# Patch embedding of a small vision transformer: three patch buffers, and the squares summed by TensorE alone

## Chip, core and metric

The kernel runs on one NeuronCore of a Trainium2 chip, as one program. The metric is the device time of one execution in microseconds (us); lower is better. A TensorE matmul in float32 shows in the trace as two records, so 18 matmul instructions are "x36" in a row.

## What is computed

64 images of 3 x 96 x 96 are cut into 36 patches each and embedded; the 37 tokens per image then pass two transformer layers (attention and a ternary feed-forward; attention and 16 experts of which each token takes two). The change lies in the embedding alone:

```python
x = jnp.transpose(img.reshape(b, C, HP, P, HP, P), (0, 2, 4, 3, 5, 1)).reshape(b, HP, HP, 768)
x = layernorm(x, ln1_g, ln1_b)                  # over the 768 values of a patch
x = jnp.einsum('bhwp,pd->bhwd', x, W) + bias    # 768 -> 256
x = layernorm(x, ln2_g, ln2_b)
x = x.reshape(b, 36, 256) + pe[None]            # and a class token in front
```

The kernel never normalises the 768 values. It folds the gain and the mean into the weights (`wc`, with one more column of ones that gives the sum of a patch), and needs the sum of the squares of each patch for the variance.

## The kernel before, in words

Three phases follow each other with a barrier between them: `setup_embed` (this one), `tower` (both layers), `experts`. The 2304 patches are six blocks of 384 (`EBLOCKS = 6`), three row blocks of 128 each (`J = 3`); a patch's 768 values are six groups of 128 on the partitions (`KF = 6`). Two contexts `a` and `b` take the blocks in turn over three rounds `it`: block 0 is a's first, block 1 b's first, and so on to block 5. Each context has one patch buffer `x`, one buffer `xx` for the squares, `z` and `tok`.

For one block the work goes like this. SP loads the patches (L514, 1152 KB). TensorE makes the products, 18 matmuls of 257 columns (L577), into three PSUM banks. ACT squares the six groups (L550). POOL adds the last three groups of squares to the first three (L609, `pair`). TensorE sums what is left over the partitions with a column of ones, 9 matmuls of one column (L584, the sums). They signal `prod_mm`; by that DVE starts the variance (L647 to L655), POOL raises it to the power -1/2 (L614), DVE makes `z` and its statistics (L662 to L675), POOL takes the second power, DVE normalises (L681, L685), POOL adds the positions (L623) and SP stores the tokens (L534) in pieces.

Each engine runs its list in program order:

- SP: the weights of the embedding, the patches of blocks 0 and 1, eight tables (`mid_loads`, L521), then `fill_dram` (L373 to L378): a strided load of the relative position table `rel_rev` and four writes. In round 0 it then waits for `prod_mm` of a and of b and loads blocks 2 and 3, stores the small tables (`store_small`, behind DVE's splitting of `rel_rev`), and only then the tokens of the round, 27 transfers. The loads of the next round follow them.
- ACT: the squares of block 0, 36 loads of tables and weights of the later phases (`late_loads`, L554), the squares of block 1, then of each further block.
- TensorE: products and sums of block 0, products of block 1, one small matmul for the ternary scale (L596), then a wait for DVE's `wq_step` (L428), the sums of block 1, and products and sums of each further block.
- POOL: the pair sum of block 0; then for each block two powers, the pair sum of the next block, and the addition of the positions.
- DVE: for each block the steps above; after block 1 the small tables and a part of the ternary weights (`ternary`), after blocks 3 and 5 further parts.

The products of a block wait for the patches (`x_loaded`) and until `z` of the same context's block before has been read out of PSUM (`z_done`).

Of the kernel before, what the change touches and what calls it, by code (L numbers as in the profile page):

```python
# [26 lines left out]
ALU = mybir.AluOpType  # L27
ACT = mybir.ActivationFunctionType
AX = mybir.AxisListType

P = 128
# [4 lines left out]
D = 256  # L36
FP = C * PATCH * PATCH
KF = FP // P
# [10 lines left out]
CTX = 2  # L49
# [6 lines left out]
EB = J * P  # L56
EBLOCKS = B * NP // EB
EITERS = EBLOCKS // CTX
POSITIONS = 3
NPAIR = NI // 2  # L60
HT = H * T
# [245 lines left out]
def setup_embed(nc, ctx, sem, d, k, h0, xn_d, tags_d, weighted_d):  # L307
    def sb(name, shape, dt=F32):
        return ctx.enter_context(nc.sbuf_tensor(name, shape, dt))

    wp = sb("wp", [P, KF, D])
    wc = sb("wc", [P, KF, D + 1])
# [68 lines left out]
    def store_small(sp):  # L381

        sp.wait_ge(cls_done, 1)
        sp.dma_start(h0[0:B * T, :].rearrange("(b t) n -> b t n", t=T)[:, 0, :], cls[:, :]).then_inc(filled, 16)

        for i in range(3):
            sp.wait_ge(rel_split, (1, 3, 5)[i])
            sp.dma_start(k.attn[1].bias[T * i:T * i + T, :, :], rel_part[i][:, :, :]).then_inc(split_out, 16)
# [89 lines left out]
    cs = []  # L478
    for s in range(CTX):
        c = Bag()  # L480
        c.s = s
        c.x = sb(f"x{s}", [P, KF, EB])
        c.xx = sb(f"xx{s}", [P, KF, EB])
        c.z = sb(f"z{s}", [P, J, D])
        c.tok = sb(f"tok{s}", [P, J, D])
        c.mean, c.var, c.rstd = (sb(f"{n}{s}", [P, J]) for n in ("e_mean", "e_var", "e_rstd"))
        c.st, c.mv = sb(f"e_st{s}", [P, J, 6]), sb(f"e_mv{s}", [P, J, 2])
        c.x_loaded, c.squared, c.prod_mm = sem(f"x_loaded{s}"), sem(f"squared{s}"), sem(f"prod_mm{s}")
        c.norm, c.powers, c.stored = sem(f"e_norm{s}"), sem(f"e_powers{s}"), sem(f"stored{s}")
        c.paired = sem(f"paired{s}")  # L490
        c.z_done, c.tok_done = sem(f"z_done{s}"), sem(f"tok_done{s}")
        cs.append(c)
    ps = k.ps
    NORM = 9

    def pieces(block, j):

# [11 lines left out]
    with nc.Block() as block:  # L509
        @block.sync  # L510
        def _(sp):
            def load(c, it):
                block = it * CTX + c.s
                sp.dma_start(c.x[:, :, :], d.x[:, EB * block:EB * (block + 1)]  # L514
                             .rearrange("(k p) n -> p k n", p=P)).then_inc(c.x_loaded, 16)

            start_loads(sp)
            for c in cs:
                load(c, 0)
            for dst, src in mid_loads:  # L520
                sp.dma_start(dst, src).then_inc(mid_loaded, 16)  # L521
            fill_dram(sp)

            def body(it, last, between=lambda: None):
                for c in cs:
                    if not last:
                        sp.wait_ge(c.prod_mm, it + 1)
                        load(c, it + 1)
                between()
                for c in cs:  # L530
                    sp.wait_ge(c.tok_done, it + 1)
                    for j in range(J):
                        for row, n, at in pieces(it * CTX + c.s, j):
                            sp.dma_start(h0[at:at + n, :], c.tok[row:row + n, j, :]).then_inc(c.stored, 16)  # L534

            body(0, False, lambda: store_small(sp))
            for it in range(1, EITERS - 1):
                body(it, False)
            body(EITERS - 1, True)
            for c in cs:  # L540
                sp.wait_ge(c.stored, 16 * stores(c, EITERS))
            sp.wait_ge(filled, 16 * 5)
            sp.wait_ge(split_out, 16 * 3)

        @block.scalar
        def _(a):
            def square(c, it):
                a.wait_ge(c.x_loaded, it * 16 + 16)
                for i in range(KF):
                    a.activation(c.xx[:, i, :], c.x[:, i, :], ACT.Square).then_inc(c.squared, 1)  # L550

            square(cs[0], 0)
            for dst, src in late_loads:
                a.dma_start(dst, src).then_inc(late_loaded, 16)  # L554
            square(cs[1], 0)
            for it in range(1, EITERS):
                for c in cs:
                    square(c, it)
            a.wait_ge(late_loaded, 16 * len(late_loads))
            a.copy(k.attn[0].bias[:, :, :], causal[:, :, :])  # L560
            a.copy(k.ident3[:, :], ident3[:, :])
            a.copy(k.route.upto_bf[:, :], k.route.upto[:, :])
            for l in range(2):
                a.mul(k.attn[l].qb[:, :], k.attn[l].qb[:, :], DH ** -0.5).then_inc(q_scaled, 1)
                for f in range(2):
                    a.activation(k.attn[l].vbm[:, f, :], k.feat_mask[:, f, :], ACT.Copy,
                                 scale=k.attn[l].vb[:, f:f + 1])

        @block.tensor
        def _(t):  # L570
            def products(c, it, first):
                t.wait_ge(c.x_loaded, it * 16 + 16)
                if not first:
                    t.wait_ge(c.z_done, it)
                for j in range(J):
                    for i in range(KF):
                        t.matmul(ps[0:P, 4 * c.s + j, 0:D + 1], c.x[:, i, P * j:P * j + P], wc[:, i, :],  # L577
                                 start=(i == 0), stop=(i == KF - 1))

            def sum_squares(c, it):  # L580
                t.wait_ge(c.paired, it + 1)
                for j in range(J):
                    for i in range(KF // 2):
                        mm = t.matmul(ps[0:P, 4 * c.s + 3, j:j + 1], c.xx[:, i, P * j:P * j + P],  # L584
                                      k.ones[:, 0:1], start=(i == 0), stop=(i == KF // 2 - 1))
                mm.then_inc(c.prod_mm, 1)

            start_tensor(t)
            t.wait_ge(centred, 1)
            t.wait_ge(gained, KF + 1)  # L590
            products(cs[0], 0, True)
            sum_squares(cs[0], 0)
            products(cs[1], 0, True)
            t.wait_ge(centred, 2)
            t.wait_ge(wsum_done, 2)
            t.matmul(k.ps[:, 7, 0:2], k.ones[:, :], wsum[:, :], start=True, stop=True).then_inc(wsum_mm, 1)  # L596
            t.wait_ge(wq_step, 1)
            sum_squares(cs[1], 0)
            for it in range(1, EITERS):
                for c in cs:  # L600
                    products(c, it, False)
                    sum_squares(c, it)

        @block.gpsimd
        def _(g):
            def pair(c, it, first):

                g.wait_ge(c.squared, it * KF + KF)
                g.tensor_tensor(c.xx[:, 0:KF // 2, :], c.xx[:, 0:KF // 2, :], c.xx[:, KF // 2:KF, :], ALU.add)\  # L609
                    .then_inc(c.paired, 1)  # L610

            def power(c, it, n):
                g.wait_ge(c.norm, it * NORM + (4, 7)[n])
                g.tensor_tensor(c.rstd[:, :], c.var[:, :], k.half[0:P, :], ALU.pow).then_inc(c.powers, 1)  # L614

            def block_steps(c, it, first, then):
                power(c, it, 0)
                power(c, it, 1)
                then()
                g.wait_ge(c.norm, it * NORM + 9)  # L620
                if not first:
                    g.wait_ge(c.stored, 16 * stores(c, it))
                g.tensor_tensor(c.tok[:, :, :], c.z[:, :, :], pos[:, (it * CTX + c.s) % POSITIONS, :, :], ALU.add)\  # L623
                    .then_inc(c.tok_done, 1)

            a, b = cs
            start_gpsimd(g)
            pair(a, 0, True)
            g.wait_ge(pos_done, 1)
            block_steps(a, 0, True, lambda: pair(b, 0, True))  # L630
            block_steps(b, 0, True, lambda: pair(a, 1, False))
            reverse_rel(g)
            for it in range(1, EITERS - 1):
                block_steps(a, it, False, lambda: pair(b, it, False))
                block_steps(b, it, False, lambda: pair(a, it + 1, False))
            last = EITERS - 1
            block_steps(a, last, False, lambda: pair(b, last, False))
            block_steps(b, last, False, lambda: None)

        @block.vector  # L640
        def _(v):
# [15 lines left out]
            def project(c, it, first):  # L657
# [10 lines left out]
                st.then_inc(c.norm, 1)  # L668
                v.wait_ge(c.norm, it * NORM + 5)
                v.nop(nofuse=True)  # L670
# [1249 lines left out]
```

## Time and profile before

| | |
|---|---|
| three runs | 1112.47, 1114.75 (median), 1116.2 us |
| the profiled execution, its own time | 1111.69 us |
| its span in the trace | 1109.3 us |
| embedding phase, up to the first load of the tower | 119.92 us |
| TensorE busy over the span | 814.1 us (73%) |
| DVE, ACT, POOL busy over the span | 689.0, 453.0, 306.1 us |

All rows below are from the one profiled execution; times count from the start of its span. A row of the timeline gives start, length (from the first to the last of the merged instructions), engine, line, operation, what is written and read, the count and, in brackets, the idle time just ahead and what ended it. SPq is SP issuing DMAs, PEld TensorE loading weights. A row of the windows gives, for one stretch, its length, the busy time and count of each engine, then the granted TensorE clock as a share of full speed, the DMA engines' share and GB/s.

### The profile page before, as it was taken

How to read it: one execution, taken by the hardware profiler on the slowest of the kernel's cores; microseconds unless marked ns; L12 is line 12 of the kernel's file. 1: busy time of each engine (PE TensorE's matmuls, PEld its weight loads, DVE VectorE, ACT ScalarE, POOL GpSimd, SP SyncE). 2: the span in 40 equal slices, each digit the busy share in tenths (PEclk: the TensorE clock that was granted, in tenths of full speed). 3: DMA queues.
4: the chain of work that ended last, by engine and by line, in shares of the span. 5: the costliest groups of instructions: out<-in, count | busy, mean ns of one | idle time of the engine just before them, and what ended most of it. 6: DMA issues, size and time to landing. Idle time of an engine off the chain costs nothing. (4 is left out here: it accounts for less than half of the span.)

```text
span 1109.3 us, 18384 instructions
## 1 busy us (share of the span) xinstructions
PE 814.1 (73%) x6591; PEld 671.1 (60%) x6591; DVE 689.0 (62%) x1526; ACT 453.0 (41%) x1030; POOL 306.1 (28%) x374
## 2 busy tenths in 40 slices
PE   7576487379997379997379889448941899999940
PEld 6565266267766267766267767346731798999930
DVE  2678286978495977496877468886745333333315
ACT  1211244735544736554636544444420343444410
POOL 1344221020331010331010240106752454555410
PEclk9688599679999669999669889758965899999975
DMA  8641100000010000020000010000017894222217
GB/s 284 191 133 29 37 23 2 0 1 2 23 45 1 1 1 1 2 66 2 1 1 2 12 34 1 1 1 1 3 44 233 284 291 154 73 72 73 71 37 252
DMA packets 54774, 68.88 MB, mean 62 GB/s; under 512 B 9571, under 2 KB 46595, under 8 KB 54415
## 3 DMA queue, kind: packets, MB, share of 16 engines
q1 hardware_dynamic: 37468, 46.10, 13.0%
q0 software_dynamic: 6576, 13.79, 4.1%
q10 hardware_dynamic: 10642, 7.83, 2.3%
q8 instruction: 55, 0.90, 0.3%
q14 instruction: 33, 0.26, 0.1%
HBM read 50.69 MB, written 17.36 MB: 61 GB/s over the span
## 5 line engine op out<-in xcount | busy, mean ns | idle before, releaser
L1089 POOL TENSOR_TENSOR t_var<-t_mv,eps 99x3 f32<-99x3 f32 x32 | 6.2, 193 | 512.3 <-DVE t_mv L847 511.9
L1277 PE MATMUL ps<-t_xt,attn_w 128*128 128x296 f32 x384 | 109.7, 437 | 3.1 <-DVE t_region L855 3.1
L1617 PE MATMUL ps<-mxt,mw 128*128 128x128 f32 x832 | 103.1, 278 | 0.0
L1617 PEld LDWEIGHTS ps<-mxt,mw 128*128 128x128 f32 x832 | 98.8, 195 | 0.1
L1630 PE MATMUL ps<-ew,mht 128*128 x416 | 98.3, 380 | 0.7 <-ACT mht L1655 0.7
L1277 PEld LDWEIGHTS ps<-t_xt,attn_w 128*128 128x128 f32 x384 | 75.4, 202 | 30.5 <-issue 5.3
L1630 PEld LDWEIGHTS ps<-ew,mht 128*128 128x128 f32 x416 | 75.1, 190 | 9.0 <-issue 0.8
L1357 PEld LDWEIGHTS ps<-t_v,t_pt 111*64 111x64 f32 (+1 forms) x1536 | 71.2, 125 | 11.7 <-issue 6.1
L1357 PE MATMUL ps<-t_v,t_pt 111*64 111x51 f32 (+3 forms) x1536 | 76.9, 214 | 0.5
L1575 POOL DMA_INDIRECT weighted_d<-mo,to_rows x52 | 51.7, 995 | 91.3 <-ACT mo L1663 91.3
L1655 ACT ACTIVATE mht<-ps,tile_b 128x128 f32<-128x128 f32 x208 | 59.2, 368 | 43.0 <-PE ps L1617 43.0
L1190 ACT ACTIVATE t_pt<-ps 111x404 f32<-111x404 f32 (+1 forms) x128 | 47.0, 421 | 68.1 <-PE ps L1345 68.1
L1737 DVE COPY mw<-ew 128x1024 f32 x52 | 36.1, 694 | 55.3 <-issue 46.2
L1155 ACT ACTIVATE t_xh<-t_h,t_shift,t_rstd 99x256 f32<-99x256 f32 x72 | 38.0, 590 | 78.8 <-POOL t_shift L1096 78.8
L1751 DVE TENSOR_TENSOR mob<-ps,eb_all 128x256 f32<-128x256 f32 x52 | 22.1, 425 | 73.1 <-PE ps L1630 73.1
L885 DVE TENSOR_REDUCE t_mx<-ps 101x16 f32<-101x592 f32 x64 | 49.3, 770 | 19.7 <-PE ps L1332 19.4
L577 PE MATMUL ps<-wc,x 128*128 128x257 f32 x216 | 52.6, 405 | 11.2 <-DMA x<-in_x 11.2
L1345 PE MATMUL ps<-ident,t_sc 101*111 101x101 f32 x384 | 51.9, 272 | 10.3 <-DVE t_v L875 8.4
L1184 ACT ACTIVATE t_sc<-t_sc 101x592 f32<-101x592 f32 x64 | 43.7, 693 | 34.1 <-DVE t_sc L887 34.0
L1178 ACT ACTIVATE t_region<-ps,attn_vbm,feat_mask 128x296 f32<-128x296 f32 x96 | 49.2, 605 | 18.5 <-PE ps L1277 18.5
L1557 POOL DMA_INDIRECT mx<-xn_d,x_rows x52 | 50.5, 970 | 21.4 <-issue 15.2
L302 POOL DMA_INDIRECT tags_d<-tags,dest x48 | 47.9, 998 | 30.2 <-DVE dest L268 17.0
(218 smaller groups left out, 1762.3 us busy)
## 6 DMA issues: line engine op xcount, KB each, us to landing
ew<-in_W SPq DMA_DIRECT2D x32, 512.0 KB, 4.7
x<-in_x SPq DMA_DIRECT2D x6, 1152.0 KB, 8.3
t_h_in<-tokens_d SPq DMA_DIRECT2D x8, 297.0 KB
base_d<-t_qf SPq DMA_DIRECT2D x8, 297.0 KB
xn_d<-t_xh SPq DMA_DIRECT2D x8, 297.0 KB
base<-base_d SPq DMA_DIRECT2D x1, 2376.0 KB
ew<-weighted_d SPq DMA_DIRECT2D x8, 297.0 KB
ew<-weighted_d ACTq DMA_DIRECT2D x8, 297.0 KB
```

The lines of the kernel that those rows point to most:

```text
L302: g.indirect_dma_start(tags_d, bass.IndirectOffsetOnAxis(ap=r.dest[i][:, col:col + 1], axis=0), r.tags[:, col, i, :], None).then_inc(sig[" ...
L577: t.matmul(ps[0:P, 4 * c.s + j, 0:D + 1], c.x[:, i, P * j:P * j + P], wc[:, i, :], start=(i == 0), stop=(i == KF - 1))
L885: v.tensor_reduce(mx, scores, AX.X, ALU.max).then_inc(c.sem["row_max"], 1)
L1178: vr = a.activation(c.vr[:, f, :, r, :], c.ps[:, 2 + f, 0:NT].rearrange(images, i=NI), ACT.Identity, bias=k.attn[l].vbm[:, f, r:r + 1], sc ...
L1277: mm = t.matmul(c.ps[:, bank, 0:NT], w[:, which, i, P * f:P * f + P], c.xt[:, i, 0:NT], start=(i == 0), stop=(i == 1))
L1345: tr = t.transpose(c.ps[0:GK, 2 + g // 4, PR * (g % 4):PR * (g % 4 + 1)], c.sc2[0:PR, q % 2, group_col(g):group_col(g) + GK], k.ident[0:PR ...
L1357: mm = t.matmul(c.ps[64 * i:64 * i + m, 3, Y0 + DV * h:Y0 + DV * (h + n)], c.pt[:, g, 64 * i:64 * i + m], c.v[:, 2 * (q % NPAIR) + i, h:h ...
L1557: g.indirect_dma_start(xb[i % XB][:, :], None, xn_d, bass.IndirectOffsetOnAxis(ap=x_rows[:, i:i + 1], axis=0)).then_inc(x_in[i % XB], 16)
L1575: g.indirect_dma_start(weighted_d, bass.IndirectOffsetOnAxis(ap=to_rows[:, i:i + 1], axis=0), c.o[:, :], None).then_inc(c.o_out, 16)
L1617: mm = t.matmul(c.ps[:, 1, P * m:P * m + P], c.w1[:, f, P * m:P * m + P], c.xt[:, f, :], start=(f == 0), stop=(f == 1))
L1630: mm = t.matmul(c.ps[:, 3, 0:D], c.ht[:, f, :], ew2[:, bass.ds(e, 1), f, :].rearrange("p o n -> p (o n)"), start=(f == 0), stop=(f == EH / ...
L1655: h = a.activation(c.ht[:, m, :], c.ps[:, 1, P * m:P * m + P], ACT.Gelu, bias=tile_b1[:, m, i:i + 1])
```

## The change

- There are three patch buffers `x0` to `x2` that the blocks take in turn (block modulo 3) instead of one for each context; each has its own semaphore `patches_in`.
- Block 2 is loaded without a wait, behind the eight tables and ahead of `fill_dram`. Blocks 3 and 4 are loaded where blocks 2 and 3 were, block 5 where block 4 was.
- POOL's pair sums are gone. TensorE's sums wait for ACT's squares directly and take all six groups: 18 matmuls of one column for each block instead of 9.
- ACT's squares of a later round wait for the sums of the same context's block before, as `xx` is still one buffer for each context.

```diff
+XBUFS = 3
...
-        c.x = sb(f"x{s}", [P, KF, EB])
...
+    patches = [sb(f"x{n}", [P, KF, EB]) for n in range(XBUFS)]
+    patches_in = [sem(f"patches_in{n}") for n in range(XBUFS)]
+
+    def patches_of(eng, c, it):
+
+        block = it * CTX + c.s
+        eng.wait_ge(patches_in[block % XBUFS], 16 * (block // XBUFS + 1))
+        return patches[block % XBUFS]
...
-            for c in cs:
-                load(c, 0)
+            for block in range(CTX):
+                load(block)
             for dst, src in mid_loads:
                 sp.dma_start(dst, src).then_inc(mid_loaded, 16)
+            for block in range(CTX, XBUFS):
+                load(block)
             fill_dram(sp)
 
-            def body(it, last, between=lambda: None):
+            def body(it, between=lambda: None):
                 for c in cs:
-                    if not last:
+                    block = it * CTX + c.s + XBUFS
+                    if block < EBLOCKS:
                         sp.wait_ge(c.prod_mm, it + 1)
-                        load(c, it + 1)
+                        load(block)
...
             def square(c, it):
-                a.wait_ge(c.x_loaded, it * 16 + 16)
+                x = patches_of(a, c, it)
+                if it > 0:
+                    a.wait_ge(c.prod_mm, it)
...
             def sum_squares(c, it):
-                t.wait_ge(c.paired, it + 1)
+                t.wait_ge(c.squared, it * KF + KF)
                 for j in range(J):
-                    for i in range(KF // 2):
+                    for i in range(KF):
                         mm = t.matmul(ps[0:P, 4 * c.s + 3, j:j + 1], c.xx[:, i, P * j:P * j + P],
-                                      k.ones[:, 0:1], start=(i == 0), stop=(i == KF // 2 - 1))
+                                      k.ones[:, 0:1], start=(i == 0), stop=(i == KF - 1))
...
-            def pair(c, it, first):
-
-                g.wait_ge(c.squared, it * KF + KF)
-                g.tensor_tensor(c.xx[:, 0:KF // 2, :], c.xx[:, 0:KF // 2, :], c.xx[:, KF // 2:KF, :], ALU.add)\
-                    .then_inc(c.paired, 1)
```

SP, from the last of the eight tables to the loads of round 0; `x` is a patch block, `prod_mm0` the sums of context a. Before:

```order
L521 DMA ident<-in_ident 128x128
L373 DMA rel_rev<-in_relT 37x16x37 [waits rel_clear]
L375 DMA tokens_d<-zero 128x256 [waits zero_set]
L376 DMA xn_d<-zero 128x256
L377 DMA tags_d<-in_tags_init 16x7704
L378 DMA weighted_d<-zero 16x256
L514 DMA x<-in_x 128x6x384 [waits prod_mm0]
L514 DMA x<-in_x 128x6x384 [waits prod_mm1]
```

With the change:

```order
L527 DMA ident<-in_ident 128x128
L520 DMA x<-in_x 128x6x384
L374 DMA rel_rev<-in_relT 37x16x37 [waits rel_clear]
L376 DMA tokens_d<-zero 128x256 [waits zero_set]
L377 DMA xn_d<-zero 128x256
L378 DMA tags_d<-in_tags_init 16x7704
L379 DMA weighted_d<-zero 16x256
L520 DMA x<-in_x 128x6x384 [waits prod_mm0]
L520 DMA x<-in_x 128x6x384 [waits prod_mm1]
```

Block 2's load has moved from behind `fill_dram` and `prod_mm0` to ahead of it; the two waiting loads are now those of blocks 3 and 4.

TensorE, from the products of block 1 to the sums of block 2 (`wc,x` are products, `ones,xx` sums). Before:

```order
L577 MATMUL ps<-wc,x 128x257 [waits x_loaded1]
L577 MATMUL ps<-wc,x 128x257 x17
L596 MATMUL ps<-wsum,ones 128x2 [waits wsum_done,centred]
L584 MATMUL ps<-ones,xx 128x1 [waits paired1,wq_step]
L584 MATMUL ps<-ones,xx 128x1 x8
L577 MATMUL ps<-wc,x 128x257 [waits z_done0,x_loaded0]
L577 MATMUL ps<-wc,x 128x257 x17
L584 MATMUL ps<-ones,xx 128x1 [waits paired0]
L584 MATMUL ps<-ones,xx 128x1 x8
```

With the change:

```order
L587 MATMUL ps<-wc,x 128x257 [waits patches_in1]
L587 MATMUL ps<-wc,x 128x257 x17
L606 MATMUL ps<-wsum,ones 128x2 [waits wsum_done,centred]
L594 MATMUL ps<-ones,xx 128x1 [waits squared1,wq_step]
L594 MATMUL ps<-ones,xx 128x1 x17
L587 MATMUL ps<-wc,x 128x257 [waits z_done0,patches_in2]
L587 MATMUL ps<-wc,x 128x257 x17
L594 MATMUL ps<-ones,xx 128x1 [waits squared0]
L594 MATMUL ps<-ones,xx 128x1 x17
```

The order of products and sums is the same; the sums of a block have doubled and wait for ACT's squares instead of POOL.

## Rows read from the trace of the kernel before

**Rows 1.** Windows: the embedding phase, all engines.

```profile
0.00:119.90 119.90, 74.50 (x352) 64.46 (x352) 71.15 (x154) 18.69 (x46) 39.85 (x37) 0.82 0.48 151
```

**Rows 2.** Timeline of TensorE's weight loads, one for each matmul record.

```profile
15.98 7.70 PEld L577 LDWEIGHTS ps<-wc,x 128*128 128x128 f32 x36 [0.33 <-issue]
23.70 2.19 PEld L584 LDWEIGHTS ps<-ones,xx 128*128 128x128 f32 x18
25.81 7.70 PEld L577 LDWEIGHTS ps<-wc,x 128*128 128x128 f32 x36
...
40.13 3.92 PEld L584 LDWEIGHTS ps<-ones,xx 128*128 128x128 f32 x18 [6.19 <-issue]
49.95 9.29 PEld L577 LDWEIGHTS ps<-wc,x 128*128 128x128 f32 x36 [5.91 <-DMA x<-in_x]
...
61.38 7.69 PEld L577 LDWEIGHTS ps<-wc,x 128*128 128x128 f32 x36
71.28 2.08 PEld L584 LDWEIGHTS ps<-ones,xx 128*128 128x128 f32 x18 [2.20 <-POOL xx L609]
78.83 10.20 PEld L577 LDWEIGHTS ps<-wc,x 128*128 128x128 f32 x36 [5.47 <-DMA x<-in_x]
...
99.67 2.08 PEld L584 LDWEIGHTS ps<-ones,xx 128*128 128x128 f32 x18 [0.81 <-POOL xx L609]
```

**Rows 3.** Timeline of POOL: one of six pair sums, and the last addition of positions.

```profile
37.42 2.60 POOL L609 TENSOR_TENSOR xx<-xx 128x1152 f32<-128x1152 f32 x1
...
110.78 1.97 POOL L623 TENSOR_TENSOR tok<-z,pos 128x768 f32<-128x768 f32 x1 [2.17 <-DVE z L685]
```

**Rows 4.** Timeline of SP, issuing DMAs.

```profile
15.82 23.58 SPq L375 DMA_DIRECT2D tokens_d<-zero  x1
...
41.16 3.39 SPq L514 DMA_DIRECT2D x<-in_x  x2
...
61.33 11.79 SPq L534 DMA_DIRECT2D tokens_d<-tok  x27
73.16 0.98 SPq L514 DMA_DIRECT2D x<-in_x  x2
...
119.92 0.76 SPq L802 DMA_DIRECT2D t_h_in<-tokens_d  x2
```

**Rows 5.** Timeline of ACT: the squares of blocks 1, 4 and 5.

```profile
33.85 2.59 ACT L550 ACTIVATE xx<-x 128x384 f32<-128x384 f32 x6 [21.02 <-issue]
...
78.81 2.59 ACT L550 ACTIVATE xx<-x 128x384 f32<-128x384 f32 x6 [23.48 <-DMA x<-in_x]
81.62 2.59 ACT L550 ACTIVATE xx<-x 128x384 f32<-128x384 f32 x6 [0.22 <-DMA x<-in_x]
```

**Rows 6.** Windows: short stretches with the granted clock (third number from the end).

```profile
36.00:37.00 1.00, 0.00 (x0) 0.00 (x0) 0.86 (x7) 0.44 (x2) 0.41 (x1) 0.59 0.38 112
...
40.00:44.00 4.00, 3.84 (x18) 3.87 (x18) 1.77 (x4) 0.00 (x0) 1.82 (x2) 0.50 0.79 245
...
53.30:59.20 5.90, 5.90 (x29) 5.15 (x28) 1.49 (x3) 2.03 (x5) 4.31 (x3) 1.00 0.05 11
...
73.00:74.00 1.00, 0.45 (x5) 0.36 (x4) 0.50 (x3) 0.00 (x0) 0.90 (x1) 0.86 0.18 51
...
84.00:89.00 5.00, 5.00 (x24) 4.36 (x24) 4.93 (x8) 2.08 (x10) 2.75 (x2) 1.00 0.09 26
```

**Rows 7.** Timeline of DVE: the ternary scale, and first and last steps of two blocks.

```profile
36.41 0.15 DVE L428 TENSOR_SCALAR wsum<-ps 128x2 f32<-128x2 f32 x1
...
44.17 0.16 DVE L647 TENSOR_SCALAR e_mean<-ps 128x3 f32<-128x3 f32 x1 [2.37 <-PE ps L584]
...
50.96 0.96 DVE L685 TENSOR_TENSOR z<-z,g 128x768 f32<-128x768 f32 x1
...
101.88 0.16 DVE L647 TENSOR_SCALAR e_mean<-ps 128x3 f32<-128x3 f32 x1 [0.47 <-PE ps L584]
...
109.74 0.96 DVE L685 TENSOR_TENSOR z<-z,g 128x768 f32<-128x768 f32 x1
```

More of the change, by code:

```diff
@@ L487, in setup_embed @@
         c.st, c.mv = sb(f"e_st{s}", [P, J, 6]), sb(f"e_mv{s}", [P, J, 2])
-        c.x_loaded, c.squared, c.prod_mm = sem(f"x_loaded{s}"), sem(f"squared{s}"), sem(f"prod_mm{s}")
+        c.squared, c.prod_mm = sem(f"squared{s}"), sem(f"prod_mm{s}")
         c.norm, c.powers, c.stored = sem(f"e_norm{s}"), sem(f"e_powers{s}"), sem(f"stored{s}")
-        c.paired = sem(f"paired{s}")
         c.z_done, c.tok_done = sem(f"z_done{s}"), sem(f"tok_done{s}")
@@ L511, in _, with load @@
         def _(sp):
[L512 to L515, printed above, removed]
+            def load(block):
+                sp.dma_start(patches[block % XBUFS][:, :, :], d.x[:, EB * block:EB * (block + 1)]
+                             .rearrange("(k p) n -> p k n", p=P)).then_inc(patches_in[block % XBUFS], 16)
             start_loads(sp)
-            for c in cs:
-                load(c, 0)
+            for block in range(CTX):
+                load(block)
             for dst, src in mid_loads:
                 sp.dma_start(dst, src).then_inc(mid_loaded, 16)
+            for block in range(CTX, XBUFS):
+                load(block)
             fill_dram(sp)
-            def body(it, last, between=lambda: None):
+            def body(it, between=lambda: None):
                 for c in cs:
-                    if not last:
+                    block = it * CTX + c.s + XBUFS
+                    if block < EBLOCKS:
                         sp.wait_ge(c.prod_mm, it + 1)
-                        load(c, it + 1)
+                        load(block)
                 between()
@@ L534, in body @@
                             sp.dma_start(h0[at:at + n, :], c.tok[row:row + n, j, :]).then_inc(c.stored, 16)
[L536 to L539, printed above, removed]
+            body(0, lambda: store_small(sp))
+            for it in range(1, EITERS):
+                body(it)
             for c in cs:
@@ L547, in square @@
             def square(c, it):
-                a.wait_ge(c.x_loaded, it * 16 + 16)
+                x = patches_of(a, c, it)
+                if it > 0:
+                    a.wait_ge(c.prod_mm, it)
                 for i in range(KF):
-                    a.activation(c.xx[:, i, :], c.x[:, i, :], ACT.Square).then_inc(c.squared, 1)
+                    a.activation(c.xx[:, i, :], x[:, i, :], ACT.Square).then_inc(c.squared, 1)
             square(cs[0], 0)
@@ L571, in products @@
             def products(c, it, first):
-                t.wait_ge(c.x_loaded, it * 16 + 16)
+                x = patches_of(t, c, it)
                 if not first:
@@ L576, in products @@
                     for i in range(KF):
-                        t.matmul(ps[0:P, 4 * c.s + j, 0:D + 1], c.x[:, i, P * j:P * j + P], wc[:, i, :],
+                        t.matmul(ps[0:P, 4 * c.s + j, 0:D + 1], x[:, i, P * j:P * j + P], wc[:, i, :],
                                  start=(i == 0), stop=(i == KF - 1))
             def sum_squares(c, it):
-                t.wait_ge(c.paired, it + 1)
+                t.wait_ge(c.squared, it * KF + KF)
                 for j in range(J):
-                    for i in range(KF // 2):
+                    for i in range(KF):
                         mm = t.matmul(ps[0:P, 4 * c.s + 3, j:j + 1], c.xx[:, i, P * j:P * j + P],
-                                      k.ones[:, 0:1], start=(i == 0), stop=(i == KF // 2 - 1))
+                                      k.ones[:, 0:1], start=(i == 0), stop=(i == KF - 1))
                 mm.then_inc(c.prod_mm, 1)
@@ L614, in power, with block_steps @@
                 g.tensor_tensor(c.rstd[:, :], c.var[:, :], k.half[0:P, :], ALU.pow).then_inc(c.powers, 1)
-            def block_steps(c, it, first, then):
+            def block_steps(c, it, first):
                 power(c, it, 0)
                 power(c, it, 1)
-                then()
                 g.wait_ge(c.norm, it * NORM + 9)
@@ L624, in block_steps @@
                     .then_inc(c.tok_done, 1)
-            a, b = cs
             start_gpsimd(g)
-            pair(a, 0, True)
             g.wait_ge(pos_done, 1)
-            block_steps(a, 0, True, lambda: pair(b, 0, True))
-            block_steps(b, 0, True, lambda: pair(a, 1, False))
+            for c in cs:
+                block_steps(c, 0, True)
             reverse_rel(g)
[L633 to L638, printed above, removed]
+            for it in range(1, EITERS):
+                for c in cs:
+                    block_steps(c, it, False)
         @block.vector
```

## The prediction

> **What bounds the kernel now.** I read the windows by phase first: the embedding is its own phase, 119.9 us of the 1109.3, and ends at a barrier [rows 1]. The tower cannot load before 119.92 [rows 4], and nothing behind the barrier is touched, so the question is when this phase ends.
>
> Next, TensorE's own list [rows 2]. Products and sums run one behind the other from 15.98 to about 101.8, and the reader should look at the brackets: TensorE stood for 6.19 us ahead of 40.13, 5.91 ahead of 49.95, 2.20 ahead of 71.28, 5.47 ahead of 78.83 and 0.81 ahead of 99.67. Two waits are for patches, two for POOL's pair sum, and the one at 40.13 ends with POOL's pair sum of block 1, which ran from 37.42 to 40.02 [rows 3]. Behind the last sums only a fixed tail follows: DVE's chain, 101.88 to 110.70 [rows 7], POOL's addition to 112.75 [rows 3], the stores and the barrier to 119.92.
>
> Why the patches are late stands on SP's list [rows 4]. Block 2 was not held by its buffer, since the sums of block 0 ended at about 25.8 [rows 2]; SP itself sat 23.58 us in one DMA issue of `fill_dram` and reached the load only at 41.16. Blocks 4 and 5 were issued at 73.16, behind the 27 token stores.
>
> Last, the clock [rows 6], because the change gives TensorE more of its cheapest-looking work. The two levels are 1.00 (2.4 GHz) and 0.50 (1.2 GHz).
>
> **The change, part by part.**
>
> *Products and sums at full clock.* A block's products take 23.70 - 15.98 = 7.72 us and nine sums 25.81 - 23.70 = 2.11 [rows 2]. Eighteen sums take 4.22, so a block takes 11.94, and all six blocks carry 2.11 us more of TensorE's time, 12.7 in total, on the path.
>
> *The pair sums.* POOL's six additions of about 2.6 us go. What they cost is the wait of TensorE, not their length.
>
> *Block 2.* Its load moves ahead of the 23.58 us issue. It stands behind the eight tables on SP's queue; a block's transfer that follows another lands 81.62 - 78.81 = 2.8 us after it [rows 5], so even at a half share of the DMA engines it lands by the early thirties, before TensorE can use it. I cost this wait at nothing; what covers it is block 1, busy until about 40.
>
> *The chain at full clock.* Block 0: 15.98 + 11.94 = 27.92. Products of block 1 to 35.64. Its sums now wait for ACT's squares, done at 33.85 + 2.59 = 36.44 [rows 5], and for DVE's ternary scale, 36.56 [rows 7]: they run 36.6 to 40.8. Four more blocks of 11.94 end at 88.6, DVE starts 0.1 later at 88.7 instead of 101.88: 13.2 us. DVE's last chain took 8.82 us there and 7.75 for block 1 (44.17 to 51.92) [rows 7]; the longer one ran beside POOL's addition for block 4, which now lies well ahead, so 1.07 more. At full clock the change is worth 14.3 us.
>
> *What the clock takes back.* This is the term I think decides. In the 4 us from 40 to 44 TensorE was busy with sums for 3.84 us and the clock stayed at 0.50; the products from 49.95 on brought it to 1.00 by 53.3 [rows 6]. Nine sums ran from 71.28 to about 73.4, and the mean of 0.86 in the row from 73 to 74 says that the clock fell at about 73.7: 4.6 us after the last weights for products (61.38 + 7.69 = 69.07), although 2.1 of those were sums [rows 2, 6]. At 36.2 (0.59 in that row) it fell 2.7 us after the last weights for products (25.81 + 7.70 = 33.51), with no sums at all. So the sums look like idleness to the clock, and they now last 4.22 us each time.
>
> The Trainium skill (TensorE: Matmul & The Clock Gate, section "Why this matters for your kernels") asks for no idle gaps between bursts of matmuls. The sums leave no gap, so by that rule the clock would stay up and rival 1 below would be the result; the row of 40 to 44 speaks against it.
>
> Price of one fall: products that began at half clock took 9.29 and 10.20 instead of 7.70 [rows 2], so 1.6 to 2.5 us for the block that follows. Within the sums: nine at half clock took 44.17 - 40.13 = 4.04 instead of 2.11 [rows 2, 7]; a fall 4.6 us after the last weights for products costs the sums nothing, one 2.7 us after them leaves 1.5 us to run at half, 1.4 more. Bounds: 1.6 and 3.9 per block. I take 1.6 for the products and 0.3 for the sums, near the low end, because 73.7 is the one fall with sums ahead of it. Five blocks follow sums and six blocks have sums: 5 x 1.6 + 6 x 0.3 = 9.8. Block 1's wait for squares and scale takes in about 0.5 of it. So 9.3.
>
> *Blocks 3 and 4.* They are issued when SP leaves `fill_dram`, before at 41.16. Block 2 now stands ahead of that issue on the same queue; the trace does not show what it would do to the stall. Bounds: its 2.8 us, or 5.6 at half share, so SP is free at 44.0 to 46.8. Block 3 landed 8.8 us after its turn (41.16 to 49.95) [rows 2, 4]: 52.8 to 55.6. With the falls TensorE asks for it at about 56.4, so it is hidden, by little; every us of SP beyond 47.6 is paid in full.
>
> *Block 5.* `store_small` ends some 5 us earlier than before, since POOL no longer does a pair sum ahead of reversing the table, and the 27 stores take 11.79 [rows 4]: issue at about 67 to 68, landing 78.81 - 73.16 = 5.65 later at 73, wanted at 80 or more. Hidden. ACT's new wait for the sums ends before the patches it needs are there.
>
> **Sum.** 14.3 - 9.3 = 5.0 us less: for the profiled execution 1111.69 becomes 1106.7. That execution is 3.1 under the median of the three runs; the four together average 1113.8, and I forecast from that: **1108.8 us**. A measurement here can tell about 0.3%, 3.3 us, from no change.
>
> **Rivals.**
>
> 1. *The clock stays up through the sums.* For it: TensorE is busy without a gap. Against it: rows 6. Then 14.3, less 2.0 because TensorE asks for block 3 at 52.8 and SP is late, 12.3: 1101.5.
>
> 2. *SP gets stuck longer in `fill_dram`* (slower). Block 2 has 768 more rows ahead of an issue that already held SP for 23.58 us. Block 3 decides from SP free at 47.6 on; no gain from 52.6, slower by over 3.3 us from 55.9. At 60 it would be 12.4 - 5.0 = 7.4 slower: 1121.2. Against it: one block's transfer is 2.8 us, and this needs 15.
>
> 3. *Block 2 is not early.* If it lands at 49.94 as before, four blocks of 11.94 + 1.9 from 49.95 end at 105.3, 3.5 later than before; the DVE chain gives 1.07 back: 1116.2. Against it: its load waits for nothing.
>
> **How the numbers follow.** Forecast 0.73, rival 1 0.14, rival 2 0.06, rival 3 0.07. The forecast's own range: 1.6 per fall and nothing in the sums gives 6.8 less, 1107.0; the middle of the bounds, 2.75 per block with 0.7 in the last sums, gives 14.3 - 14.0 = 0.3 less, 1113.5. The range takes in rival 1 at its low end, 1101.0, and ends a us above that middle, 1114.5. Faster by over 0.3%: most of the forecast (0.56) and rival 1 (0.14), 0.70. Within: 0.15 of the forecast and 0.07 of the others, 0.22. Slower: 0.08.
>
> **What would show it.** Right: TensorE without waits over 1 us from 16 to the last sums but for the one ahead of block 1's; the granted clock at 0.50 at each start of products from block 1 on, back at 1.00 some 3 us later; last sums at about 98; tower's first load at about 115. Wrong: a clock of 1.00 through all sums (rival 1), a products row that waits for `x` at block 3 (rival 2) or block 2 (rival 3), or sums that cost much more than 4.5 us each.

## The result and the profile after

| | before | after |
|---|---|---|
| median of 15 runs | 1116.2 us (1112.18 to 1120.01) | 1110.78 us (1108.16 to 1116.2) |
| the profiled execution, its own time | 1111.69 us | 1114.3 us |
| its span | 1109.3 us | 1112.2 us |
| tower's first load (end of the embedding phase) | 119.92 us | 116.51 us |
| last sums reach DVE | 101.88 us | 99.53 us |

The ratio of after to before is 0.996, with a 95% interval of 0.9943 to 0.9977: faster by over 0.3% at the middle of the interval, and by 2.6 to 6.4 us of 1116.2 over its width. The two profiled executions stand the other way round, and the last two lines of the table say why this is no contradiction: the embedding phase ended 3.4 us earlier, and the tower and the experts, which the change doesn't touch, took 2 and 4 us longer in this execution. Later executions bear this out (see "The repeats").

The windows of the kernel after: the embedding phase (the row that answers to [rows 1]) and, below it, pieces of it: the sums of block 1, the sums of block 2, and three stretches of the products of block 3. Columns as in [rows 1]; the clock is the third number from the end.

```profile
0.00:116.50 116.50, 89.70 (x460) 79.01 (x460) 61.30 (x154) 18.59 (x46) 23.77 (x31) 0.84 0.50 155
...
39.60:44.40 4.80, 4.80 (x36) 4.80 (x36) 0.43 (x1) 2.33 (x6) 1.81 (x1) 0.82 0.18 48
54.70:58.70 4.00, 4.00 (x38) 3.97 (x36) 3.48 (x7) 1.19 (x3) 0.34 (x1) 1.00 0.09 26
59.00:60.00 1.00, 1.00 (x5) 0.89 (x5) 0.97 (x3) 0.67 (x2) 0.00 (x0) 0.86 0.14 31
60.00:61.00 1.00, 1.00 (x3) 0.74 (x3) 0.91 (x5) 1.00 (x3) 0.00 (x0) 0.50 0.34 84
63.00:64.00 1.00, 1.00 (x5) 0.83 (x5) 0.97 (x4) 0.00 (x0) 0.00 (x0) 0.93 0.28 82
```

TensorE is 15.2 us busier than before (89.70 against 74.50) in a phase 3.4 us shorter: the waits that are gone paid for the added sums and for what the clock took. Now the place of the clock's fall. The sums of block 2 run at 1.00 throughout; the mean of 0.86 from 59 to 60 puts the fall at about 59.7, one us *into* the products of block 3, and it is over at about 63.1, the mean of 0.93 in the last row.

The timeline of TensorE's weight loads after, which answers to [rows 2]:

```profile
15.75 7.69 PEld L587 LDWEIGHTS ps<-wc,x 128*128 128x128 f32 x36 [0.33 <-issue]
23.46 4.20 PEld L594 LDWEIGHTS ps<-ones,xx 128*128 128x128 f32 x36
27.59 9.37 PEld L587 LDWEIGHTS ps<-wc,x 128*128 128x128 f32 x36
36.99 0.41 PEld L606 LDWEIGHTS ps<-wsum,ones 128*128 128x128 f32 x2
39.57 4.97 PEld L594 LDWEIGHTS ps<-ones,xx 128*128 128x128 f32 x36 [2.17 <-issue]
44.42 10.19 PEld L587 LDWEIGHTS ps<-wc,x 128*128 128x128 f32 x36
54.63 4.20 PEld L594 LDWEIGHTS ps<-ones,xx 128*128 128x128 f32 x36
58.76 9.37 PEld L587 LDWEIGHTS ps<-wc,x 128*128 128x128 f32 x36
...
95.20 4.20 PEld L594 LDWEIGHTS ps<-ones,xx 128*128 128x128 f32 x36
```

Of the five waits of before, one is left, 2.17 us ahead of 39.57. Every later block reads like block 3: products 9.37, sums 4.20. The 9.37 is 1.68 more than block 0's 7.69 at full clock.

What that wait is for stands in the list of TensorE's waits after, from 14 to 116 us (us in total, times, longest): it is its only entry.

```profile
PE ps L594 <- ACT xx L560: 2.1, 1, 2.1
```

It is for ACT's squares, and why these are late stands on ACT's timeline (ACTq is ACT issuing DMAs; it answers to [rows 5]):

```profile
36.36 0.45 ACTq L564 DMA_DIRECT2D attn_ob<-in_L_bo  x1
36.86 5.07 ACT L560 ACTIVATE xx<-x 128x384 f32<-128x384 f32 x12 [24.92 <-issue]
53.30 2.59 ACT L560 ACTIVATE xx<-x 128x384 f32<-128x384 f32 x6 [11.37 <-DMA x<-in_x]
59.34 2.59 ACT L560 ACTIVATE xx<-x 128x384 f32<-128x384 f32 x6 [3.44 <-PE ps L594]
75.62 2.59 ACT L560 ACTIVATE xx<-x 128x384 f32<-128x384 f32 x6 [13.70 <-DMA x<-in_x]
```

Look where the squares of block 1 begin: 36.86, right behind ACT's last table load, against 33.85 before [rows 5]. ACT issues the tower's tables between the squares of blocks 0 and 1, and here these issues ended 3 us later. That block 2's transfer, ahead on SP's queue, is the reason is shown by the other runs: the last table load was issued between 33.01 and 34.27 in the four executions without the early load (both of before, e2, e4), and between 36.23 and 36.70 in the four that have this load and the same list on ACT (both of after, e1, e3). The 12 squares are those of blocks 1 and 2 in one run: block 2's patches were there. Block 3 landed at 53.30 and block 5 at 75.62, both ahead of TensorE's use.

SP's timeline, which answers to [rows 4]:

```profile
14.77 0.44 SPq L520 DMA_DIRECT2D x<-in_x  x1
...
16.03 27.35 SPq L376 DMA_DIRECT2D tokens_d<-zero  x1
...
45.12 1.01 SPq L520 DMA_DIRECT2D x<-in_x  x2
...
69.89 0.39 SPq L520 DMA_DIRECT2D x<-in_x  x1
...
116.51 0.76 SPq L800 DMA_DIRECT2D t_h_in<-tokens_d  x2
```

The issue in `fill_dram` that held SP for 23.58 us [rows 4] now holds it for 27.35.

### The profile page after: what moved, and what is told of

Read it like the earlier page. It is cut to its first block and busy times, and to the rows that moved or that the text cites. A ratio compares the mean times of both kernels' runs of the same rounds, so it can differ in the third digit from the quotient of the medians.

```text
span 1112.2 us, 18598 instructions
## 1 busy us (share of the span) xinstructions
PE 826.3 (74%) x6699; PEld 682.7 (61%) x6699; DVE 680.9 (61%) x1526; ACT 453.5 (41%) x1030; POOL 289.9 (26%) x368
## 5 line engine op out<-in xcount | busy, mean ns | idle before, releaser
L1735 DVE COPY mw<-ew 128x1024 f32 x52 | 36.1, 694 | 55.6 <-issue 45.3
L587 PE MATMUL ps<-wc,x 128*128 128x257 f32 x216 | 57.6, 433 | 0.0
L866 DVE TENSOR_SCALAR t_region<-t_region,head_mask 128x592 f32<-128x592 f32 x64 | 41.2, 709 | 24.5 <-ACT t_region L1167 24.3
```

What stands on the lines that cost most here:

```text
L587: t.matmul(ps[0:P, 4 * c.s + j, 0:D + 1], x[:, i, P * j:P * j + P], wc[:, i, :], start=(i == 0), stop=(i == KF - 1))
```

## The experiments

My theory: the gain is one of waits (block 2's early load and the missing pair sum, only together), and it is cut to about a third by the clock, which falls after each block's 18 sums. Rivals: the third buffer alone brings the gain; the sums alone do; or the products are slower for another reason than the clock, such as the patches or the order of the work on ACT and SP.

Each run stands beside runs of before on its own chip. The third column is the end of the embedding phase in each kernel's own profiled execution, to be held against 119.92 of before; the ratio is to before.

| kernel | edit | phase ends | ratio, 95% interval |
|---|---|---|---|
| after | | 116.51 | 0.996 (0.9943 to 0.9977) |
| e1 | three buffers, pair sums kept | 122.57 | 1.0029 (1.0012 to 1.0046) |
| e2 | two buffers, no pair sums | 120.22 | 0.9999 (0.9976 to 1.0022) |
| e4 | after, block 2 behind `fill_dram` | 121.77 | 1.0009 (0.9988 to 1.0029) |
| e3 | after, sums row block by row block | 114.17 | 0.9945 (0.9923 to 0.9967) |
| e5 | after, squares of block 1 first | 115.41 | 0.9936 (0.9909 to 0.9963) |
| e6 | e3 in all blocks, e5 and two moves | 106.32 | 0.9866 (0.9838 to 0.9894) |
| e7 | e6, sums of a block in one run again | 114.70 | 0.9924 (0.9908 to 0.9941) |

### e1: three buffers, with POOL's pair sums

```diff
             def sum_squares(c, it):
-                t.wait_ge(c.squared, it * KF + KF)
+                t.wait_ge(c.paired, it + 1)
                 for j in range(J):
-                    for i in range(KF):
+                    for i in range(KF // 2):
...
             start_gpsimd(g)
+            pair(a, 0)
...
-                block_steps(c, 0, True)
+            block_steps(a, 0, True, lambda: pair(b, 0))
```

> Three patch buffers and the early load of block 2 as in the change, but POOL's pair sums and the nine sums per block as before. Theory (the buffers alone give nothing, because POOL's list holds the pair sum of a block behind the second power of the block before): sums of block 1 at about 42 instead of 39.6 in the changed kernel, sums of block 3 wait for POOL until about 73, last variance starts at about 104 instead of 99.5, first load of the tower at about 121: 1 to 2 us slower than before and 5 slower than the change. Rival (the patches were the bound, the pair sums were hidden): no falls of the clock in the short sums, last variance at about 88, tower's first load at about 105, 15 us faster than before.

Measured: the phase ended at 122.57, 1.6 us later than I expected, and the kernel was slower than before, 1.0029 with its whole interval above 1. TensorE's weight loads in e1:

```profile
42.58 3.92 PEld L595 LDWEIGHTS ps<-ones,xx 128*128 128x128 f32 x18 [9.15 <-issue]
...
72.96 3.92 PEld L595 LDWEIGHTS ps<-ones,xx 128*128 128x128 f32 x18 [6.16 <-POOL xx L619]
...
101.55 3.92 PEld L595 LDWEIGHTS ps<-ones,xx 128*128 128x128 f32 x18 [4.20 <-POOL xx L619]
```

The waits for patches are gone, and the waits for POOL have taken them over: 9.15, 6.16 and 4.20 us. An early block is of no use while the sums stand behind POOL's list, and nine sums in 3.92 us are sums at half clock [rows 2, 6].

### e2: no pair sums, with two buffers

Before, with POOL's `pair` taken out and TensorE's sums as after:

```diff
-                t.wait_ge(c.paired, it + 1)
+                t.wait_ge(c.squared, it * KF + KF)
                 for j in range(J):
-                    for i in range(KF // 2):
+                    for i in range(KF):
```

> The sums of all six groups on TensorE without POOL's pair sums, but two patch buffers and the loads as before. Theory: sums of block 1 at 36.6 to 40, block 2 still lands at about 50 and its products begin at half clock, then four blocks of about 13.5: last variance at about 104, first load of the tower at about 121, 1 us slower than before. Rival (the waits for POOL were what the change removed, the patches hide): last variance at about 99 to 100 as in the change, tower's first load at about 117.

Measured: no difference, 0.9999. TensorE's weight loads in e2:

```profile
37.34 4.09 PEld L583 LDWEIGHTS ps<-ones,xx 128*128 128x128 f32 x36 [0.34 <-DVE wsum L428]
49.25 10.74 PEld L576 LDWEIGHTS ps<-wc,x 128*128 128x128 f32 x36 [7.82 <-DMA x<-in_x]
60.02 4.20 PEld L583 LDWEIGHTS ps<-ones,xx 128*128 128x128 f32 x36
64.15 7.69 PEld L576 LDWEIGHTS ps<-wc,x 128*128 128x128 f32 x36
```

The sums of block 1 start 2.8 us earlier than in [rows 2], and TensorE then stands 7.82 us for block 2: the wait for POOL became a longer wait for patches. The last row will matter for the clock: these products, of block 3, follow 18 sums and ran at full clock.

### e4: the third buffer without the early load

```diff
                 sp.dma_start(dst, src).then_inc(mid_loaded, 16)
+            fill_dram(sp)
             for block in range(CTX, XBUFS):
                 load(block)
-            fill_dram(sp)
```

> The changed kernel with block 2's load put behind fill_dram instead of ahead of it; nothing else. Theory (the early place of this load is the gain, the third buffer by itself is not): SP is free at about 41, block 2 lands at about 50, four blocks of 13.5 follow: last variance at about 104, tower's first load at about 121, 4.5 us slower than the change and 1 slower than before. Rival (the third buffer pays at the later blocks): less than 2 us slower than the change.

Measured: 121.77, and 1.0009 in time. SP sat 23.15 us in the issue, as before, and the products of block 2 waited 5.24 us for patches:

```profile
49.83 10.04 PEld L587 LDWEIGHTS ps<-wc,x 128*128 128x128 f32 x36 [5.24 <-DMA x<-in_x]
```

ACT's squares of block 1 began at 34.77, two us earlier than in after, as the list of table loads no longer had block 2's transfer beside it. So the place of the load in SP's list carries the gain, and the third buffer only allows it. The longer sums and the products of 9.37 and more stay while the wait is back, and the phase ends 1.85 us after that of before.

### e3: the same matmuls, sums row block by row block

```diff
+            def by_rows(c, it, first):
...
+                for j in range(J):
+                    row_products(c, x, j)
+                    if j == 0:
+                        t.wait_ge(c.squared, it * KF + KF)
+                    mm = row_sums(c, j)
```

Each block has the same 18 products and 18 sums; six sums follow each six products. Block 1 alone keeps its old order.

> The changed kernel with the same matmuls in another order: in all blocks but block 1 the six sums of a row block stand right behind its six products (7.72 and 4.22 us per block as before, in three pieces). Theory (long runs of sums let the clock fall): the clock stays at 1.00 from block 2's first products to the last sums, a block takes 11.9 instead of 13.5, last variance at about 94 instead of 99.5, first load of the tower at about 111, 5.5 us faster than the change. Rival (the falls have another cause, such as the wait ahead of block 1's sums or the share of sums in the whole): blocks stay at 13.5, tower's first load at about 116.5, no faster than the change.

The windows of e3: the sums of block 1, still in one run, and all of blocks 3 to 5.

```profile
39.90:47.50 7.60, 7.57 (x36) 7.60 (x36) 0.00 (x0) 2.37 (x6) 1.71 (x1) 0.50 0.42 127
60.00:97.00 37.00, 37.00 (x230) 33.92 (x229) 26.03 (x74) 7.06 (x21) 10.58 (x9) 1.00 0.26 79
```

And its weight loads: the sums of block 1, the first row block of block 3, and the same of block 4.

```profile
39.90 7.76 PEld L595 LDWEIGHTS ps<-ones,xx 128*128 128x128 f32 x36 [4.72 <-issue]
...
61.47 2.48 PEld L590 LDWEIGHTS ps<-wc,x 128*128 128x128 f32 x12
63.98 1.52 PEld L595 LDWEIGHTS ps<-ones,xx 128*128 128x128 f32 x12
...
73.31 2.48 PEld L590 LDWEIGHTS ps<-wc,x 128*128 128x128 f32 x12
```

The second window is the answer: 37 us at 1.00, and a block from 61.47 to 73.31 takes 11.84 us where after takes 13.5. The number of sums is the same, so the order alone decides. The first window shows the other side: sums (36 records) that began at half clock behind a wait of 4.72 us, then kept TensorE busy for 7.57 us of 7.60, and the clock never rose. The Trainium skill (TensorE: Matmul & The Clock Gate, section "Why this matters for your kernels") asks to keep TensorE busy, without long idle gaps between bursts of matmuls. Here TensorE was busy for 7.57 of 7.60 us and stayed at 0.50: the measurement differs from the rule, and it decides. That block 1 missed its clock, which I had not put into the expectation, is most of the 3 us by which the phase ended later than I expected (these sums ended 3.1 us later than in after). In time e3's interval overlaps after's; the phase, 2.3 us shorter, and the windows tell them apart.

### e5: the squares of block 1 ahead of ACT's table loads

```diff
             square(cs[0], 0)
+            square(cs[1], 0)
             for dst, src in late_loads:
                 a.dma_start(dst, src).then_inc(late_loaded, 16)
-            square(cs[1], 0)
```

> The changed kernel with ACT's squares of block 1 ahead of its 36 table loads; nothing else. Theory (block 1's sums wait for these squares, 2.2 us in the changed kernel): they start when the ternary scale is read, at about 37.7 instead of 39.6; tower's first load at about 115, 1.5 to 2 us earlier than with the change. Rival (the table loads, now 3 us later, keep SP in fill_dram longer): SP free at 48 or later, block 3 lands at 57 or later, and its products wait for it: tower's first load at 116.5 or later.

Measured: 115.41. TensorE's weight loads in e5:

```profile
24.23 5.35 PEld L594 LDWEIGHTS ps<-ones,xx 128*128 128x128 f32 x36
29.46 9.90 PEld L587 LDWEIGHTS ps<-wc,x 128*128 128x128 f32 x36
...
40.14 4.09 PEld L594 LDWEIGHTS ps<-ones,xx 128*128 128x128 f32 x36 [0.34 <-DVE wsum L429]
44.15 9.37 PEld L587 LDWEIGHTS ps<-wc,x 128*128 128x128 f32 x36
```

The wait for squares is gone; what is left is 0.34 for DVE's ternary scale. Of the 2.17 us, 1.1 came through to the end of the phase. In this execution block 0 began 0.77 us later and the clock fell already inside block 0's sums (5.35 instead of 4.20), so the sums of block 1 began no earlier than after's. How much the wait costs when block 0 keeps its clock is not measured here. In time e5's interval overlaps after's.

### e6 and e7: every cause at once, and the order alone undone

e6 takes e3's order into all six blocks (in block 1 the matmul for the ternary scale and the waits stand between the row blocks), e5's squares, DVE's preparation of the ternary scale ahead of block 0, and block 3's load ahead of `fill_dram`:

```diff
+            sp.wait_ge(cs[0].prod_mm, 1)
+            load(XBUFS)
             fill_dram(sp)
...
             start_vector(v)
+            prepare_ternary(v)
             for c in cs:
...
-                if c.s == 0:
-                    prepare_ternary(v)
```

> All that the runs so far point to, on top of the change: the sums of each row block behind its products in every block, the ternary scale's matmul behind the first row block of block 1 and DVE's reading of it ahead of the first variance, ACT's squares of block 1 ahead of the table loads, block 3's load ahead of fill_dram. Theory: six blocks of 11.84 without a wait from 15.5 on, clock at 1.00 throughout, last variance at about 87, tower's first load at about 104 to 105: 11 to 12 us faster than the change, 16 to 17 faster than before. Rival (something else late, the table rel_rev or SP's stall): a wait of several us in front of block 4 or 5, tower's first load at 108 or later.

The windows of e6, all six blocks:

```profile
16.00:87.00 71.00, 71.00 (x434) 64.90 (x432) 50.26 (x122) 12.13 (x33) 16.73 (x15) 1.00 0.56 173
```

TensorE is busy for 71.00 of 71.00 us at 1.00. The phase ended at 106.32, and the kernel took 0.9866 of before (0.9838 to 0.9894), which beats both kernels of this study. It ended 1.3 to 2.3 us later than I expected, and DVE's timeline of e6 says why:

```profile
86.85 0.96 DVE L695 TENSOR_TENSOR z<-z,g 128x768 f32<-128x768 f32 x1
87.73 0.15 DVE L657 TENSOR_SCALAR e_mean<-ps 128x3 f32<-128x3 f32 x1
87.91 1.79 DVE L659 SCALAR_TENSOR_TENSOR e_mean<-e_mean 128x3 f32<-128x3 f32 x1
```

DVE is still in block 4 when the last sums are done, starts on block 5 without a pause, and its second step then takes 1.79 us beside POOL's addition (87.89, 1.80 long) instead of 0.16. In this run the end of the phase hangs on DVE.

e7 is e6 with one thing undone:

```diff
                 for j in range(J):
                     row_products(c, x, j)
-                    if j == 0:
-                        t.wait_ge(c.squared, it * KF + KF)
+                t.wait_ge(c.squared, it * KF + KF)
+                for j in range(J):
                     mm = row_sums(c, j)
```

In block 1 the first six sums go behind the last products in the same way.

> e6_rows_and_order with one part undone: the sums of a block again in one run behind all its products, in every block. Theory (long runs of sums let the clock fall, 1.67 us for each following block): blocks of 13.5 again, last variance at about 96 instead of 87.7, tower's first load at about 113 instead of 106.3, 6 to 7 us slower than e6. Rival (in e6 the moved loads and squares made the gain): tower's first load at 106 to 108.

TensorE's weight loads in e7:

```profile
52.83 4.20 PEld L590 LDWEIGHTS ps<-ones,xx 128*128 128x128 f32 x36
56.95 9.37 PEld L585 LDWEIGHTS ps<-wc,x 128*128 128x128 f32 x36
66.35 4.20 PEld L590 LDWEIGHTS ps<-ones,xx 128*128 128x128 f32 x36
```

The 9.37 is back, which is 1.68 more for the products of each later block, and the phase ends at 114.70, 8.4 us after e6's. Nothing but the order of TensorE's own matmuls separates the two kernels; of the 8.4, about 2 belong to this execution's first block, which began 0.63 us later than e6's and had its sums in 5.64 us instead of the 4.20 of full clock. In whole times on one chip the two differed by less, 1109.04 against 1104.8 us (e6 run again, below). The profiled executions show where the other 4 us went: the tower took the same, 716.2 us in e7 and 715.9 in e6 again, and the experts 276.2 against 280.8. Why the experts took longer there stays open.

### The repeats

> The kernel before once more, for the spread of one execution. Theory (the embedding phase repeats closely, the tower behind it varies): tower's first load between 119 and 121.5, the time from there to the end of the tower anywhere between 732 and 740 us.

> The changed kernel once more, for the spread of one execution. Theory: tower's first load between 115 and 117.5, blocks of 13 to 14 us again with the clock at 0.50 at the start of the products, the tower between 732 and 740 us.

> e6_rows_and_order once more, beside e7 on one chip. Theory: tower's first load at 106 to 107, the clock at 1.00 from 16 to 87; 15 us faster than before. Rival: a tower's first load that varies by more than 2 us between executions, so that e7's difference would say little.

Before and after a second time: the phase ended at 119.50 and 116.36, a gain of 3.1 us, and this time the executions took 1114.9 and 1111.33 us. From the end of the phase to the end of TensorE's last matmul, in the experts, the four executions took 945.1 and 949.0 us (before) and 951.3 and 948.6 us (after). The tower alone, to the experts' first load, took 714.6 and 717.5 us (before) and 716.9 and 717.0 us (after), under the 732 to 740 that I expected. So the phase repeats within 0.5 us and what follows scatters by 6 us: a change of this size is read from its phase, or from many runs, and not from two spans. e6 again: the phase ended at 106.37, with one wait of 0.76 us for squares, and the time was 0.9881 of before (0.9862 to 0.9901), 13.3 us by the medians instead of 15.

## Why the prediction was right, and where it was not

The time came out as forecast, 1110.78 against 1108.8, in the range; by the medians the gain is 5.4 us and by the ratio 4.5, where 5.0 was forecast. In the phase itself, the only part that the change touches, 3.4 and 3.1 us were seen, 1.6 and 1.9 less than forecast. That the whole time gained so nearly 5.0 is therefore in part luck: what it shows beyond the phase is not traced to anything.

- **Absolute time.** The forecast went from a mean of 1113.8 over four times of before; fifteen runs gave 1116.2. That base was 2.4 too low, and it is more than the whole miss of 2.0 in the time.
- **Chain at full clock.** Right. Block 0 was done at 27.59 (27.92 forecast), products 7.69 and sums 4.20. DVE's last chain took 7.75 us, from 99.53 to 107.28, as forecast without POOL's addition beside it.
- **What the clock takes back.** The size was right, the place wrong. Measured are five blocks' products that took longer than at full clock, four by 1.68 (9.37) and one by 2.50 (10.19), and 0.77 more in the sums of block 1 (4.97): 10.0 us against a sum of 9.8. That these agree is in part luck too: the products cost 1.2 more than forecast and the sums 1.0 less. And the forecast put half clock at each start of products and 0.3 us into every block's sums; the trace shows the sums of block 2 at 1.00 and the fall about one us into the products of block 3. e3 and e7 show that the order of sums and products decides it. e2 shows a limit of the picture: the price is not due behind every run of sums, as its products of block 3, behind block 2's sums, took 7.69; why is not known.
- **Block 1's sums: the step that failed.** They were to start at 36.6 at full clock and at about 38.0 by the sum, which adds 1.9 for one slow block and lets the wait take in 0.5. They started at 39.57, since ACT's table loads ended 3 us later and the squares with them. The prediction took ACT's 33.85 from the trace of before as fixed, although it had itself put another transfer beside those loads. The wait and the two matmuls of the ternary sum ahead of it made 2.6 us of standing and small work where about half a us was left in the sum. So these sums began 1.6 us late, and the last sums came 1.5 us after the 98 of the forecast: this one step is the phase's missing 1.6.
- **Blocks 2 to 5.** Right. Block 2 was early; SP was free at 45.12 (44.0 to 46.8 forecast); block 3 landed at 53.30 (52.8 to 55.6) for products that began at 58.76; block 5 was issued at 69.89, two to three us later than forecast, as the small tables were stored by 58.7, 2.6 us earlier than before and not 5; it landed at 75.62 and was hidden.
- **Rivals.** 1, a clock that stays up: no, the windows of after show the fall. 2, SP stuck: it was held 3.8 us longer, not 15. 3, block 2 late: its products followed without a wait, and e4, which makes that rival true, ended the phase at 121.77.

## What to carry to other kernels

Two changes that each bring nothing, or cost a little, can pay together when each only hands the wait to the other; so follow the wait past the one that is removed before pricing it. A run of 18 matmuls with one moving column keeps TensorE busy but, with one exception in e2, did not hold its clock here: threaded in small groups between the large products, the same matmuls ran at 1.00. When a transfer is moved ahead, look at the lists of issues of the other engines: here ACT's ended some 3 us later, and what stood behind it had to be priced again.

## What the hardware showed that I had not expected

- An early transfer delayed *issues* on another engine and on its own: with block 2's load ahead, ACT's last table load was issued at 36.36 instead of 33.35, and SP's own stuck issue grew from 23.58 to 27.35 us.
- POOL's pair sums slowed DVE, which I had not priced (my 1.07 us were for POOL's addition of the positions). The groups of DVE in the embedding phase show it at the normalising step: the same 18 instructions take 914 ns each in e1 (pair sums kept), 789 ns before, and 409 ns after. The group in e1 (busy us, mean ns, idle before):

```profile
L691 DVE TENSOR_SCALAR z<-z,e_mv,e_rstd 128x256 f32<-128x256 f32 x18 | 15.5, 914 | 5.3 <-POOL e_rstd L624 5.3
```

The same group after:

```profile
L679 DVE TENSOR_SCALAR z<-z,e_mv,e_rstd 128x256 f32<-128x256 f32 x18 | 6.3, 409 | 4.8 <-POOL e_rstd L618 4.8
```

In e1 three of these in a row took 3.3 us in four of the six blocks, each time beside a pair sum (as the one from 70.30 to 72.91), and 1.06 in the other two.

- In e4, e5 and e7 the clock fell inside the sums of block 0 (5.43, 5.35 and 5.64 us), in after and e2 only behind them (4.20). Block 0's products began at 16.81, 16.52 and 16.22 in the former, at 15.75 and 15.35 in the latter; whether that is the reason was not tested.
